# Attention heads of a decoder layer: transposes replaced by a second product of the scores

## The chip, the core and the metric

The kernel runs on one core of a Trainium2 chip. The core has a matrix engine (PE, or TensorE, which writes only to PSUM), a vector engine (DVE), an activation engine (ACT), a general engine (POOL, which cannot reach PSUM) and a queue engine (SP) that issues transfers. Each works through its own instructions in order and waits on semaphores. The metric is the device time in microseconds (us) of one execution.

## The reference

The input is x (2 sequences of 256 tokens, 128 channels) and a context of 512 tokens per sequence. Three blocks follow each other, each added to its input and then normalised: causal attention with 16 heads of 8 channels, two-way attention with the context, and a feed-forward part with 8 experts. The change touches the first block only:

```
q = _rmsnorm(_rope(q), q_norm_w); k = _rmsnorm(_rope(k), k_norm_w)
attn = jnp.einsum('bqhd,bkhd->bhqk', q, k) * (1.0 / np.sqrt(D))
attn = jax.nn.softmax(jnp.where(causal, attn, -jnp.inf), axis=-1)
out = jnp.einsum('bhqk,bkhd->bqhd', attn, v).reshape(B, T, C)
x = _layernorm(x + out @ w_out.T)
```

## The kernel before, in words

Everything stays in SBUF. Each engine has one program, written out by hand as a list of calls, and this list is the order of the work. Heads are numbered m = 0 to 31, 16 for each sequence b.

**Front.** `project` multiplies x by the weights of q and k, ACT squares, `mean_squares` and `rstd_of` give the norm, `rotate` and `normalise` (DVE) finish q and k. Both are then split into three bf16 pieces: `piece0` and `piece1` on ACT, the rests between them on DVE (q) and on POOL (k). For the first eight heads `rows(p)` copies the pieces into the tiles Q6 and K6 with selecting matmuls and `rows_out`; for the other heads SP writes the pieces to DRAM and reads them back into Q6 and K6, sequence 0 first, and `scores(8)` and `scores(16)` wait for these transfers.

**Heads.** A causal score block of a head is 128x128 and 128x256, so 384 columns. `scores(m)` (PE) makes the negated scores, with the queries on the partitions. `maxes(m)` (DVE, L673) adds the mask, writes the block to `probs` and leaves the row extreme in `nmax`. `exps(m)` (ACT, L426) takes the exponential in place in two instructions. `transposes(m)` (PE, L1122) turns the three 128x128 blocks in fp32, and `trans_out(m)`, on DVE for even m (L682) and on ACT for odd m (L433), copies them to `probsT`. `values(g)` multiplies four heads by the values, with sums of the rows beside them.

**Around the heads.** PE also projects the context (`ctx_k`, `ctx_q`, `ctx_v`). When the 16 heads of a sequence are done, `sums_beside`, `sums` and `attn_norm` divide, `attn_out` projects, `norm1_in` (DVE) takes mean and variance, `rs_norm(0, b)` (POOL) the reciprocal root, `x1_out` (DVE, L711) writes the normalised tokens, and `x_t(0, b)` (PE, L1156) turns them. POOL also splits the weights of the eight experts into two parts (`split_weights`, a cast L341 and a subtraction L342), each after its transfer.

**Warming.** Ahead of `project(0, 0)` PE runs 14 matmuls on a zeroed tile (`warm`), whose results nobody reads.

Of the kernel before, what the change touches and what calls it, by code (L numbers as in the profile page):

```python
# [7 lines left out]
BF16 = mybir.dt.bfloat16  # L8
# [17 lines left out]
NR = 4  # L26
# [17 lines left out]
def post_norm_decoder(nc, xT, x_tok, ctxT, w_qkv, w_out, w_x, small, gating, linear, const_f, const_b, out):  # L44
# [8 lines left out]
    with ctx:  # L53
# [61 lines left out]
        nmax = sb("nmax", [P, M, 2])  # L115
        probs = sb("probs", [P, 4, BLOCKS * P])
# [6 lines left out]
        def after_heads(at, n):  # L123
# [65 lines left out]
        gl, acts = (x[:, :, :].rearrange("p i n -> p (i n)")[:, 0:4 * T].rearrange("p (i n) -> p i n", i=4)  # L189
                    for x in (probs, probsT))  # L190
# [22 lines left out]
        def trans_bank(m):  # L213
            return banks[4 + m % 2]
# [7 lines left out]
            proj vproj sq_done ms_done rs_done rot_done qkn_done p0 p1 p2q p2k r1q r1k rows_mm q_rows k_rows vp_done  # L222
            ctx_mm kv_ev q_ev s_done max_done exp_done t_mm t_done_v t_done_a pv_done sum_done rsum_done attn_done
# [8 lines left out]
        q_saved, k_saved, q6_in, k6_in = ([sem(n + "_%d" % b) for b in range(B)] for n in ("q_saved", "k_saved", "q6_in", "k6_in"))  # L232
        in_gat = [sem("in_gat%d" % i) for i in range(3)]
# [13 lines left out]
        def _(sp):  # L247
# [52 lines left out]
        def _(pool):  # L300
# [22 lines left out]
            for b in range(B):  # L323
                c = slice(b * T, (b + 1) * T)
                pool.wait_ge(S["p0"], 2 * b + 2)
                nc.gpsimd.tensor_tensor(res[:, 1, c], qkn[:, 1, c], piece[:, 1, 0, c], ALU.subtract).then_inc(S["r1k"], 1)
                pool.wait_ge(S["p1"], 2 * b + 2)
                pool.wait_ge(S["r1k"], b + 1)
                nc.gpsimd.tensor_tensor(piece[:, 1, 2, c], res[:, 1, c], piece[:, 1, 1, c], ALU.subtract).then_inc(S["p2k"], 1)
# [22 lines left out]

            split_weights(0)
            rs_norm(0, 0)
            for n in range(1, 8):
                split_weights(n)
# [10 lines left out]
        def _(act):  # L367
# [33 lines left out]
            def piece1(i, b):  # L401
                c = slice(b * T, (b + 1) * T)
                act.wait_ge(S[("r1q", "r1k")[i]], b + 1)
# [17 lines left out]
            def exps(m):  # L421

                act.wait_ge(S["max_done"], m + 1)
                for t, cols in enumerate((slice(0, P), slice(P, 3 * P))):
                    p = probs[:, m % 4, cols]
                    ins = A(p, p, ACT.Exp, scale=-1.0, bias=nmax[:, m, t:t + 1])  # L426
                ins.then_inc(S["exp_done"], 1)

            def trans_out(m):
# [3 lines left out]
                A(probsT[:, m % 8, :], trans_bank(m)[:, 0:BLOCKS * P], ACT.Copy).then_inc(S["t_done_a"], 1)  # L433

# [63 lines left out]
            square(0, 1)  # L498
            piece0(0, 0)
            piece0(1, 0)  # L500
            square(1, 1)
            rstd_of(0, 1)
            piece1(0, 0)
            piece1(1, 0)
            rstd_of(1, 1)
            rows_out(0)
            piece0(0, 1)
            piece0(1, 1)
            piece1(0, 1)
# [7 lines left out]
            trans_out(1)  # L517
            exps(3)
            exps(4)
            trans_out(3)  # L520
            for n in range(5, 8):
                exps(n)
            trans_out(5)
            exps(8)
            trans_out(7)
            for n in range(9, 12):
                exps(n)
            trans_out(9)
            exps(12)
            trans_out(11)  # L530
            for n in range(13, 16):
                exps(n)
            trans_out(13)
            ctx_k_out(0)
            trans_out(15)
            exps(16)
# [994 lines left out]
```

## Time and profile before

| | |
|---|---|
| three runs | 132.27, 133.14, 133.22 us, median 133.14 |
| the profiled execution, whole time | 132.67 us |
| its span, first to last instruction | 130.9 us |
| busy in the span | PE 114.9 us (88%), DVE 99.9 (76%), ACT 76.7 (59%), POOL 31.1 (24%) |
| mean granted TensorE clock | 0.95 of full speed |

The span is what the views of the trace show; 1.8 us of the execution's time lie around it. Busy times overlap, since the engines work side by side, and a matmul's recorded duration includes the depth of the pipeline, so the distance between starts is the better price of a matmul.

### The profile page before, as it was taken

What the parts mean: (1) busy time and instruction counts of PE and PEld (TensorE: products, weight loads), DVE (VectorE), ACT (ScalarE), POOL (GpSimd) and SP (SyncE); (2) the same over time, 40 slices, a digit from 0 to 9 for tenths busy, and PEclk for the clock granted to TensorE, in tenths of its full rate; (3) what the DMA queues carried; (4) which work ended last, traced back from release to release, by engine and by line L of the source; (5) the groups of instructions that cost most, each with busy time, mean ns of one, the idle gap of its engine ahead of it and who ended that gap; (6) DMA issues with size and microseconds to landing.
All of it is one profiled execution on the core that took longest, in us unless ns stands there. A gap on an engine that the chain in (4) does not pass through costs nothing.

```text
span 130.9 us, 2790 instructions
## 1 busy us (share of the span) xinstructions
PE 114.9 (88%) x858; PEld 92.4 (71%) x858; DVE 99.9 (76%) x375; ACT 76.7 (59%) x193; POOL 31.1 (24%) x60
## 2 busy tenths in 40 slices
PE   6996599999997659999979988989999999999930
PEld 2484245766546548757678647989999999999930
DVE  4679866789659889989655899966889998664761
ACT  3059787799949957899543536671433853343200
POOL 8702240000003399993002042000042002000011
PEclk9999855599999999999999999999999999999995
DMA  3990124335997205410000000000000000100001
GB/s 76 395 405 10 51 54 112 87 96 143 188 315 259 81 3 153 124 48 0 0 5 3 0 0 0 3 0 3 5 0 0 0 5 0 43 0 5 0 0 40
DMA packets 7398, 8.87 MB, mean 68 GB/s; under 512 B 920, under 2 KB 5336, under 8 KB 7256
## 3 DMA queue, kind: packets, MB, share of 16 engines
q1 hardware_dynamic: 6952, 7.83, 20.1%
q10 hardware_dynamic: 432, 0.87, 1.9%
q8 instruction: 7, 0.11, 0.3%
q14 instruction: 7, 0.06, 0.2%
HBM read 7.55 MB, written 1.15 MB: 66 GB/s over the span
## 4 chain that ended last, share of the span: by engine, by line
PE 65%; DVE 15%; ACT 12%; issue 4%; POOL 1%; POOLq 1%; DVEq 0%; ACTq 0%
PE psum L1022 57%; PE psum L1122 6%; ACT probs L426 4%; DVE x L711 2%; DVE probs L673 2%; ACT probsT L433 1%; DVE probsT L682 1%; DVE attnT L692 1%; PE psum L1156 1%; ACT L581 1%; DVE nm L732 1%; ACT after L459 1%; PE psum L1199 1%; DVE arena L623 1%; ACT Q L419 1%
## 5 line engine op out<-in xcount | busy, mean ns | idle before, releaser
L426 ACT ACTIVATE probs<-probs,nmax 128x128 f32<-128x128 f32 x64 | 24.0, 445 | 2.7 <-DVE nmax L673 2.5
L492 ACT ACTIVATE probs<-psum 128x256 f32<-128x256 f32 x32 | 12.0, 384 | 19.6 <-PE psum L1022 19.6
L673 DVE CUSTOM_DVE_ANT_0 probs<-cf,psum 128x128 f32<-128x128 f32 x64 | 19.1, 349 | 0.9 <-PE psum L1022 0.8
L1022 PE MATMUL psum<-x_hi,gat_hi 128*128 128x256 f32 x64 | 19.8, 309 | 0.0
L849 DVE TENSOR_TENSOR probsT<-psum,probs 128x256 f32<-128x256 f32 x32 | 13.0, 419 | 8.4 <-ACT probs L492 4.2
L1022 PE MATMUL psum<-x_hi,gat_lo 128*128 128x256 f32 x64 | 18.0, 282 | 0.0
L1022 PE MATMUL psum<-x_lo,gat_hi 128*128 128x256 f32 x64 | 18.0, 281 | 0.0
L1022 PE MATMUL psum<-lin_s,probsT 128*128 128x128 f32 x128 | 16.6, 276 | 0.4 <-DVE probsT L849 0.4
L1122 PE MATMUL psum<-cf,probs 128*128 128x128 f32 x96 | 16.4, 294 | 0.5 <-ACT probsT L433 0.4
L335 POOL TENSOR_SCALAR sd<-mv 128x2 f32<-128x2 f32 x6 | 1.3, 220 | 61.8 <-DVE mv L704 35.0
L1022 PEld LDWEIGHTS psum<-lin_s,probsT 128*128 128x128 f32 x128 | 15.5, 192 | 0.5 <-issue 0.5
L1122 PEld LDWEIGHTS psum<-cf,probs 128*128 128x128 f32 x96 | 11.5, 151 | 4.5 <-ACT probs L426 2.6
L1022 PEld LDWEIGHTS psum<-x_lo,gat_hi 128*128 128x128 f32 x64 | 12.1, 190 | 0.1
L1022 PEld LDWEIGHTS psum<-x_hi,gat_hi 128*128 128x128 f32 x64 | 12.1, 189 | 0.1
L1022 PEld LDWEIGHTS psum<-x_hi,gat_lo 128*128 128x128 f32 x64 | 12.1, 188 | 0.0
L682 DVE COPY probsT<-psum 128x384 f32<-128x384 f32 x16 | 8.8, 553 | 3.7 <-PE psum L1122 3.4
L1022 PE MATMUL psum<-K,Q 128*128 128x256 bf16 x64 | 10.3, 276 | 0.8 <-DVE nmax L673 0.8
L342 POOL TENSOR_TENSOR gat_lo<-piece,gat_hi 128x512 fp32r<-128x512 f32 x8 | 10.3, 1288 | 0.6
L341 POOL CAST gat_hi<-piece 128x512 fp32r<-128x512 f32 x8 | 4.9, 614 | 21.8 <-DMA piece<-gating 21.8
L433 ACT ACTIVATE probsT<-psum 128x384 f32<-128x384 f32 x16 | 7.7, 481 | 2.7 <-PE psum L1122 2.4
L836 DVE SCALAR_TENSOR_TENSOR pre<-psum,comb,pre 128x128 f32<-128x128 f32 x28 | 8.4, 344 | 0.7 <-PE psum L1022 0.6
L1022 PEld LDWEIGHTS psum<-K,Q 128*128 128x128 bf16 x64 | 5.7, 107 | 4.3 <-issue 2.2
(150 smaller groups left out, 219.4 us busy)
## 6 DMA issues: line engine op xcount, KB each, us to landing
piece<-gating SPq DMA_DIRECT2D x8, 256.0 KB, 2.9
lin_s<-linear SPq DMA_DIRECT2D x1, 1024.0 KB, 4.7
cb<-const_b SPq DMA_DIRECT2D x1, 672.0 KB, 8.6
cf<-const_f SPq DMA_DIRECT2D x1, 544.0 KB, 5.3
ctxT_s<-ctxT SPq DMA_DIRECT2D x1, 512.0 KB, 7.4
wx_s<-w_x ACTq DMA_DIRECT2D x1, 512.0 KB, 7.5
k_rows<-piece SPq DMA_DIRECT2D x6, 64.0 KB, 2.2
K<-k_rows SPq DMA_DIRECT2D x2, 192.0 KB, 3.9
```

The source lines that it names most:

```text
L341: link(nc.gpsimd.tensor_copy(gat_hi[:, e, :], raw[:, e % 3, :]))
L342: nc.gpsimd.tensor_tensor(gat_lo[:, e, :], raw[:, e % 3, :], gat_hi[:, e, :].bitcast(F32), ALU.subtract).then_inc(S["w_split"], 1)
L426: ins = A(p, p, ACT.Exp, scale=-1.0, bias=nmax[:, m, t:t + 1])
L433: A(probsT[:, m % 8, :], trans_bank(m)[:, 0:BLOCKS * P], ACT.Copy).then_inc(S["t_done_a"], 1)
L492: A(gl[:, n % 4, :], banks[FBANKS[n % 3]][:, 0:T], ACT.Gelu_apprx_tanh).then_inc(S["gl_done"], 1)
L673: ins = V.tensor_tensor_reduce(out=probs[:, m % 4, cols], in0=mask[:, P * (1 - t):], in1=score_bank(m)[:, cols], scale=1.0, scalar=FORBIDD ...
L682: V.tensor_copy(probsT[:, m % 8, :], trans_bank(m)[:, 0:BLOCKS * P]).then_inc(S["t_done_v"], 1)
L711: V.tensor_scalar(dst[:, t, :], pre[:, t, :], mv[:, i, t, 0:1], rs_ln[:, i, t:t + 1], ALU.subtract, ALU.mult).then_inc(S[done], 1)
L836: V.scalar_tensor_tensor(out=pre[:, t, :], in0=banks[DOWN[m % 2]][:, (t % 2) * P:(t % 2 + 1) * P], scalar=comb[:, t, e:e + 1], in1=(pre if ...
L849: V.tensor_tensor(acts[:, n % 4, :], banks[FBANKS[n % 3]][:, T:2 * T], gl[:, n % 4, :], ALU.mult).then_inc(S["act_done"], 1)
L1022: return nc.tensor.matmul(out, lhsT, rhs, start=start, stop=stop, **kw)
L1122: ins = nc.tensor.transpose(trans_bank(m)[:, i * P:(i + 1) * P], probs[:, m % 4, i * P:(i + 1) * P], ident)
```

## The change

A head no longer goes through exponentials in SBUF and a transpose. PE computes the scores a second time with the keys on the partitions (`turned`, 384 columns in bf16), into the PSUM bank where the transposes went. The row maximum still comes from the scores with the queries on the partitions; `maxes` now writes its block to a bf16 tile that nobody reads, and leaves the maximum in `rmax`. POOL adds mask and maximum into a bf16 block of 384 columns (`shift_of`), and PE adds this block, multiplied by the identity, to the turned scores in the same bank (`shift`, three matmuls of 128 columns). One exponential of 384 columns (`exps`) then goes from PSUM straight to `probsT`. `transposes` and both `trans_out` are gone.

```diff
+            def shift_of(m):
+                pool.wait_ge(S["max_done"], m + 1)
+                if m >= 4:
+                    pool.wait_ge(S["t_mm"], m - 3)
+                for t, cols in enumerate((slice(0, P), slice(P, 3 * P))):
+                    ins = nc.gpsimd.tensor_scalar(shifts[:, m % 4, cols], constf("mask")[:, P * (1 - t):], rmax[:, m, t:t + 1], None, ALU.add)
+                ins.then_inc(S["shift_done"], 1)
...
             def exps(m):
-                act.wait_ge(S["max_done"], m + 1)
-                for t, cols in enumerate((slice(0, P), slice(P, 3 * P))):
-                    p = probs[:, m % 4, cols]
-                    ins = A(p, p, ACT.Exp, scale=-1.0, bias=nmax[:, m, t:t + 1])
-                ins.then_inc(S["exp_done"], 1)
-
-            def trans_out(m):
                 act.wait_ge(S["t_mm"], m + 1)
                 if m >= 8:
                     act.wait_ge(S["pv_done"], m // 4 - 1)
-                A(probsT[:, m % 8, :], trans_bank(m)[:, 0:BLOCKS * P], ACT.Copy).then_inc(S["t_done_a"], 1)
+                A(probsT[:, m % 8, :], turned_bank(m)[:, 0:BLOCKS * P], ACT.Exp, scale=-1.0).then_inc(S["exp_done"], 1)
...
             def maxes(m):
-                    ins = V.tensor_tensor_reduce(out=probs[:, m % 4, cols], in0=mask[:, P * (1 - t):], in1=score_bank(m)[:, cols],
-                                                 scale=1.0, scalar=FORBIDDEN, op0=ALU.add, op1=ALU.min,
-                                                 accum_out=nmax[:, m, t:t + 1])
+                    ins = V.tensor_tensor_reduce(out=masked[:, m % 2, cols], in0=mask[:, P * (1 - t):], in1=score_bank(m)[:, cols],
+                                                 scale=-1.0, scalar=-FORBIDDEN, op0=ALU.add, op1=ALU.max,
+                                                 accum_out=rmax[:, m, t:t + 1])
...
+            def fill(bank, n):
+                if bank == 0:
+                    pe.wait_ge(rot_done[0], 1)
+                for _ in range(n):
+                    mm(banks[bank][:, 0:T], warm[:, 0:P], warm[:, 0:T])
...
+            def turned(m):
+                if m >= 2:
+                    pe.wait_ge(S["exp_done"], m - 1)
+                o = turned_bank(m)
+                mm(o[:, 0:T], K6[:, h // 2, q0:q0 + P], Q6[:, h, q0:q0 + T], stop=False, skip_group_check=True)
+                mm(o[:, T:3 * P], K6[:, h // 2, q0 + P:q0 + T], Q6[:, h, q0 + P:q0 + T], start=False, stop=False, skip_group_check=True)
+
+            def shift(m):
+                pe.wait_ge(S["shift_done"], m + 1)
+                o = turned_bank(m)
                 for i in range(BLOCKS):
-                    ins = nc.tensor.transpose(trans_bank(m)[:, i * P:(i + 1) * P], probs[:, m % 4, i * P:(i + 1) * P], ident)
+                    ins = mm(o[:, i * P:(i + 1) * P], shifts[:, m % 4, i * P:(i + 1) * P], identb, start=False, skip_group_check=True)
                 ins.then_inc(S["t_mm"], 1)
...
+            fill(3, 13)
+            fill(3, 14)
             project(0, 0)
             project(1, 0)
             mean_squares(0, 0)
+            mean_squares(1, 0)
+            fill(0, 6)
             v_project()
-            mean_squares(1, 0)
```

The lists of calls of all engines are written anew. The first place is the start of PE's program (MATMUL rows; `warm` is the zeroed tile, `arena,cf` is `mean_squares`, `wqkv_s,xT_s` is `v_project`). Before:

```order
L1022 MATMUL psum<-warm 128x480 x6
L1022 MATMUL psum<-xT_s,wqkv_s 128x256 [waits in_wqkv,in_x]
L1022 MATMUL psum<-xT_s,wqkv_s 128x256 x3
L1022 MATMUL psum<-arena,cf 128x256 [waits sq_done,in_cf]
L1022 MATMUL psum<-wqkv_s,xT_s 128x128 x4
L1022 MATMUL psum<-arena,cf 128x256 [waits sq_done]
```

And now:

```order
L984 MATMUL psum<-warm 128x480 x6
L984 MATMUL psum<-warm 128x256 x27
L984 MATMUL psum<-xT_s,wqkv_s 128x256 [waits in_wqkv,in_x]
L984 MATMUL psum<-xT_s,wqkv_s 128x256 x3
L984 MATMUL psum<-arena,cf 128x256 [waits sq_done,in_cf]
L984 MATMUL psum<-arena,cf 128x256 [waits sq_done]
L984 MATMUL psum<-warm 128x256 [waits rot_done_0]
L984 MATMUL psum<-warm 128x256 x5
L984 MATMUL psum<-wqkv_s,xT_s 128x128 x4
```

So 27 matmuls of 256 columns stand ahead of the first projection, the mean square of k no longer stands behind `v_project`, and 6 more such matmuls stand ahead of that. In the same part of the program `normalise(1, 0)` and `rest1(0)` now stand ahead of `v_in` on DVE, and the pieces of sequence 0 ahead of the squares of sequence 1 on ACT.

The second place is POOL's program from head 23 on. Before, the splits of the weights (L341, L342) and the reciprocal roots (L335, L336) were nearly all there was:

```order
L341 CAST gat_hi<-piece 128x512 [waits in_gat0]
L342 TENSOR_TENSOR gat_lo<-piece,gat_hi 128x512 [waits chain_p]
L335 TENSOR_SCALAR sd<-mv 128x2 [waits mv_done0]
L336 TENSOR_TENSOR rs_ln<-sd,nhalf 128x2 [waits chain_p]
L341 CAST gat_hi<-piece 128x512 [waits in_gat1]
```

Now (L340 is `shift_of`, L353 and L354 are the split, L347 and L348 are `rs_norm`):

```order
L340 TENSOR_SCALAR shifts<-cf,rmax 128x256
L353 CAST gat_hi<-piece 128x512 [waits in_gat0]
L354 TENSOR_TENSOR gat_lo<-piece,gat_hi 128x512 [waits chain_p]
L340 TENSOR_SCALAR shifts<-cf,rmax 128x128 [waits t_mm,max_done]
L340 TENSOR_SCALAR shifts<-cf,rmax 128x256
L340 TENSOR_SCALAR shifts<-cf,rmax 128x128 [waits t_mm,max_done]
L340 TENSOR_SCALAR shifts<-cf,rmax 128x256
L347 TENSOR_SCALAR sd<-mv 128x2 [waits mv_done0]
L348 TENSOR_TENSOR rs_ln<-sd,nhalf 128x2 [waits chain_p]
```

Twenty-four heads' blocks now stand ahead of the first split. One further split stands behind head 28, one behind head 29, and the last five behind head 31, ahead of `rs_norm(0, 1)`.

The third place is PE's program around heads 11 to 13. Each head has a pair of `scores` (`K,Q`), a pair of `turned` (`Q,K`) and three of `shift` (`cb,shifts`):

```order
L984 MATMUL psum<-K,Q 128x256 [waits max_done]
L984 MATMUL psum<-K,Q 128x128
L984 MATMUL psum<-Q,K 128x256 [waits exp_done]
L984 MATMUL psum<-Q,K 128x128
L984 MATMUL psum<-cb,shifts 128x128 [waits shift_done]
L984 MATMUL psum<-cb,shifts 128x128 x2
L984 MATMUL psum<-probsT,VP 32x256 [waits exp_done]
L984 MATMUL psum<-probsT,VP 32x256 x3
L984 MATMUL psum<-probsT,VP 32x128 x4
```

Where PE waited for `exp_done` ahead of a transpose, it now waits for `exp_done` ahead of `turned`, because the bank must be free, and for POOL's `shift_done` ahead of `shift`.

## Rows read from the trace of the kernel before

**Rows 1.** The page: granted TensorE clock in 40 slices of the span, in tenths.

```profile
PEclk9999855599999999999999999999999999999995
```

**Rows 2.** Windows by stage: length, busy us (instructions) per engine, PEclk, DMA.

```profile
core 0: us, PE busy (x) PEld busy (x) DVE busy (x) ACT busy (x) POOL busy (x), PEclk, DMA share, GB/s
12.00:15.00 3.00, 1.22 (x8) 0.79 (x8) 2.93 (x9) 2.42 (x7) 1.47 (x2) 1.00 0.13 33
15.50:25.50 10.00, 9.26 (x44) 5.74 (x45) 6.67 (x32) 8.07 (x23) 1.34 (x2) 0.50 0.30 79
72.00:125.50 53.50, 52.13 (x402) 48.63 (x400) 42.42 (x147) 24.64 (x60) 5.42 (x14) 1.00 0.01 4
```

**Rows 3.** The page, costliest groups: line, engine, out<-in, shapes, count | busy, mean ns.

```profile
L426 ACT ACTIVATE probs<-probs,nmax 128x128 f32<-128x128 f32 x64 | 24.0, 445 | 2.7 <-DVE nmax L673 2.5
L673 DVE CUSTOM_DVE_ANT_0 probs<-cf,psum 128x128 f32<-128x128 f32 x64 | 19.1, 349 | 0.9 <-PE psum L1022 0.8
L335 POOL TENSOR_SCALAR sd<-mv 128x2 f32<-128x2 f32 x6 | 1.3, 220 | 61.8 <-DVE mv L704 35.0
L682 DVE COPY probsT<-psum 128x384 f32<-128x384 f32 x16 | 8.8, 553 | 3.7 <-PE psum L1122 3.4
L433 ACT ACTIVATE probsT<-psum 128x384 f32<-128x384 f32 x16 | 7.7, 481 | 2.7 <-PE psum L1122 2.4
```

**Rows 4.** Timeline of PE, three places: start, us, instructions.

```profile
27.50 0.67 PE L1022 MATMUL psum<-K,Q 128*128 128x256 bf16 x6
...
53.17 0.34 PE L1022 MATMUL psum<-K,Q 128*128 128x256 bf16 x2
53.35 0.50 PE L1122 MATMUL psum<-cf,probs 128*128 128x128 f32 x3
53.68 0.33 PE L1022 MATMUL psum<-K,Q 128*128 128x256 bf16 x2
...
71.81 0.38 PE L1156 MATMUL psum<-cf,x 128*128 128x128 f32 x2
```

**Rows 5.** Timeline of POOL: a memset, and the splits of the weights.

```profile
2.81 1.81 POOL L313 MEMSET VP<- 128x2048 f32 x1
...
46.41 0.61 POOL L341 CAST gat_hi<-piece 128x512 fp32r<-128x512 f32 x1
47.11 1.28 POOL L342 TENSOR_TENSOR gat_lo<-piece,gat_hi 128x512 fp32r<-128x512 f32 x1
48.32 0.61 POOL L341 CAST gat_hi<-piece 128x512 fp32r<-128x512 f32 x1
```

**Rows 6.** Timeline around the pieces of sequence 0: start, us, engine.

```profile
10.41 0.61 DVE L654 COPY VP<-psum 128x64 f32<-128x64 f32 x4
10.94 0.47 DVE L632 SCALAR_TENSOR_TENSOR arena<-arena,sm_s 128x256 f32<-128x256 f32 x1
...
13.64 0.67 POOL L329 TENSOR_TENSOR piece<-res,piece 128x256 bf16<-128x256 f32 x1 [0.83 <-ACT piece L404]
```

**Rows 7.** Timeline of the SP queue: start, us, issues.

```profile
11.89 0.71 SPq L264 DMA_DIRECT2D q_pieces<-piece  x1
...
20.91 0.79 SPq L279 DMA_DIRECT2D K<-k_rows  x2
```

**Rows 8.** The page, DMA issues: out<-in, queue, count, KB each, us to landing.

```profile
K<-k_rows SPq DMA_DIRECT2D x2, 192.0 KB, 3.9
```

**Rows 9.** Timeline of DVE, four places.

```profile
38.66 0.28 DVE L673 CUSTOM_DVE_ANT_0 probs<-cf,psum 128x128 f32<-128x128 f32 x1
...
46.79 1.67 DVE L711 TENSOR_SCALAR x<-pre,mv,rs_ln 128x128 f32<-128x128 f32 x2
...
69.57 0.25 DVE L704 BATCH_NORM_AGGREGATE mv<-stats 128x2 f32<-128x6 f32 x2
...
70.97 0.60 DVE L711 TENSOR_SCALAR x<-pre,mv,rs_ln 128x128 f32<-128x128 f32 x2 [1.15 <-POOL rs_ln L336]
```

**Rows 10.** Timeline of ACT, the last copy of a turned head.

```profile
60.91 0.49 ACT L433 ACTIVATE probsT<-psum 128x384 f32<-128x384 f32 x1
```

More of the change, by code:

```diff
@@ L592, in _ @@
             table(gelu_set)
-            for n in range(14, 32):
+            for n in range(21, 32):
                 gelu(n)
@@ L1129, in values @@
                     pe.wait_ge(S["vp_done"], 2)
-                for m in range(4 * g, 4 * g + 4):
-                    pe.wait_ge(*transposed(m))
+                pe.wait_ge(S["exp_done"], 4 * g + 4)
                 half, i = g % 4 // 2, g % 2
@@ L1290, in _ @@
             mean_squares(0, 1)
+            rows(0)
             mean_squares(1, 1)
-            rows(0)
+            scores(0)
+            turned(0)
+            scores(1)
             rows(1)
-            scores(0)
-            scores(1)
-            rows(2)
+            turned(1)
             scores(2)
             scores(3)
-            transposes(0)
+            shift(0)
+            rows(2)
+            shift(1)
+            turned(2)
+            shift(2)
+            scores(4)
             rows(3)
-            scores(4)
@@ L1314, in _ @@
+            shift(7)
+            turned(8)
             scores(11)
-            transposes(7)
+            turned(9)
+            values(1)
+            shift(8)
+            shift(9)
             scores(12)
-            transposes(8)
-            values(1)
-            transposes(9)
-            transposes(10)
-            for n in range(13, 16):
-                scores(n)
-            transposes(11)
-            transposes(12)
+            scores(13)
+            turned(10)
+            shift(10)
@@ L1325, in _ @@
+            scores(14)
+            turned(11)
+            shift(11)
+            scores(15)
+            turned(12)
+            shift(12)
             values(2)
-            transposes(13)
+            turned(13)
+            shift(13)
+            turned(14)
             ctx_k(0)
-            transposes(14)
-            transposes(15)
+            shift(14)
             ctx_q(0)
+            turned(15)
+            shift(15)
+            ctx_v(0)
+            values(3)
             scores(16)
+            turned(17)
@@ L1359, in _ @@
             values(5)
+            shift(24)
+            turned(25)
+            shift(25)
             scores(28)
-            transposes(25)
+            turned(26)
             scores(29)
-            transposes(26)
+            turned(27)
+            shift(26)
+            scores(30)
+            shift(27)
+            x_t(0, 0)
+            turned(28)
+            shift(28)
+            scores(31)
+            turned(29)
+            values(6)
+            v_char(0)
+            qk_char(0)
@@ L1364, in _ @@
+            shift(29)
+            turned(30)
+            ctx_k(1)
+            turned(31)
+            s1(0)
             s2(0)
-            scores(30)
-            transposes(27)
-            scores(31)
-            s1(0)
+            shift(30)
+            shift(31)
             s1(1)
-            transposes(28)
-            ctx_k(1)
-            transposes(29)
-            transposes(30)
             s2(1)
-            transposes(31)
-            values(6)
             values(7)
+            ctx_q(1)
```

433 lines of the change are left out of this document (201 added, 232 removed).

## The prediction

> **What bounds the kernel now.** I read the granted clock over the span first, then windows by stage, then the groups, then the timelines of the engines around the heads.
>
> The clock row [rows 1] shows one weak stretch. From 12.0 to 15.0 us PE was busy for 1.22 of 3.0 us; from 15.5 to 25.5 it then ran at 0.50, which is 1.2 of 2.4 GHz, and was busy 9.26 of 10.0 us [rows 2]. This is where the first eight heads lie. Afterwards the clock is full to the end.
>
> From 72.0 to 125.5 us PE is busy 52.1 of 53.5 us [rows 2]. That part is bound by PE, its matmuls stay the same, and so whatever moves its start moves the end. The point that I follow is `x_t(0, 1)`, at 71.81 us [rows 4]: behind it stands the same PE work in both kernels.
>
> In the heads ACT is the engine with most to do. A head costs it two exponentials of 445 ns on average and half a copy of 481 ns [rows 3], 1.13 us by durations. DVE pays two L673 of 349 ns and half a copy of 553 ns [rows 3], 0.97 us. Starts lie closer than durations say, as everywhere here: two POOL instructions overlap by 0.07 us (47.11 + 1.28 against 48.32 [rows 5]). The first sequence took from `scores(8)`, at 27.50 us [rows 4], to the first `maxes` of the second sequence, at 38.66 [rows 9]. From there to `x_t(0, 1)` it took 33.15 us.
>
> **What the change does, part by part.** ACT: two exponentials and half a copy become one instruction of 384 columns from PSUM; the copy of the same form took 481 ns [rows 3]. ACT has 0.65 us a head less. DVE loses the half copy, 0.28 us a head. The new output type of L673 I cost at nothing, since DVE has room for it.
>
> PE: one pair of `scores` starts 0.18 us ahead of what follows (53.17 to 53.35), and three fp32 transposes take 0.33 us (53.35 to 53.68) [rows 4]. `turned` has the columns of `scores`, 0.18 us; `shift` has 384 columns too, in three pieces, between 0.18 us (by columns) and 0.33 us (as the transposes). I take 0.20. A head costs PE 0.05 us more, 1.6 us over 32 heads, which lies in PE's waits in the heads.
>
> POOL: this is the price that decides. The trace has no `tensor_scalar` of this size. It has one of 2 columns, 220 ns [rows 3], a memset of 2048 columns in 1.81 us (0.88 ns each), a cast of 512 in 0.61 us and a subtraction with two inputs of 512 in 1.28 us [rows 5]. Lower bound: 220 ns plus the cast's slope above that, (614 - 220)/510 = 0.77 ns, gives 317 + 416 ns for the two blocks, less 0.14 overlap: 0.59 us a head. Upper bound: the two-input rate, (1285 - 220)/510 = 2.1 ns, gives 485 + 753 - 140 = 1.10 us. `shift_of` has one tensor input, like cast and memset; by the memset's 0.88 ns it is 0.64 us, and with a little for its semaphore I take 0.70.
>
> The Trainium skill, GPSIMD Engine Reference, § Performance versus the Vector engine, has about 1.8 cycles an element at 1.2 GHz as the good case of a software loop, with 769 ns for 512 elements. The cast here needs 614 ns, so the trace is faster than this for one operation; by that figure a head would be an estimated 0.87 us on POOL and the whole change about nothing. It is the second rival below, whose price comes from rows.
>
> Start: 27 matmuls of 256 columns stand ahead of `project(0, 0)`, which PE now starts as soon as it has finished warming (6.11 us [rows 4]). At 0.18 us for 384 columns each takes 0.12 us, together +3.2 us; nothing hides them, since everything waits for this projection. Given back: `normalise(1, 0)` started at 10.94, right after four of `v_in`'s copies begun at 10.41 [rows 6]; these are now behind it, and the mean square of k no longer waits for `v_project`. With the squares of sequence 1 out of ACT's way I count 0.65 us by the time the first pieces are ready. So SP's first issue moves from 11.89 [rows 7] to about 14.4, +2.5. SP's queue is then limited by its own issues: the transfers into K6 were issued at 20.91 over 0.79 us [rows 7] and took 3.9 us to land [rows 8], so at about 25.4, and now at 27.9.
>
> First sequence: heads 0 to 7 need no transfer. They start near 18.3 as before, and pass by 27 at either clock. `scores(8)` starts at 28.0, +0.5. Eight heads at POOL's 0.70 us, with 0.8 before the first and the two context projections and `values(3)` on PE behind the last, put the first `maxes` of sequence 1 at 38.0 instead of 38.66: **-0.7** in all.
>
> Second sequence: I follow POOL's queue. It begins 0.6 us after that `maxes`, at 38.6. Up to the moment when it is free for `rs_norm(0, 1)` it has 16 heads at 0.70 (11.2), eight splits at 1.91 (46.41 to 48.32 [rows 5], 15.3) and `rs_norm(0, 0)` (1.0): 27.5 us, to 66.1. The root takes 1.0 and `x1_out` 0.6 [rows 9], so `x_t(0, 1)` stands at 67.8. The other chain to this point ends at nearly the same time: mean and variance came at 69.82 [rows 9], 8.4 us after the last copy of a turned head at 61.40 [rows 10]. POOL passes head 31 at 38.6 + 11.2 + three splits 5.7 + 1.0 = 56.5, its exponential is done at 57.2, plus 8.4 is 65.6, 0.5 us before POOL is free. From 71.81 to 67.8 is **-4.0**, which includes the -0.7.
>
> Clock: between its projections and `scores(2)` PE still waits for ACT and POOL. I count 2.2 us of work in the five us from 15.4; before the clock fell last time PE had been about as idle. If it falls, heads 3 to 7 run at half rate and `scores(8)` comes up to 1.5 us after its transfer. I take **+0.8**.
>
> Sum: 132.67 - 4.0 + 0.8 = 129.5 us against the profiled execution, which lies 0.5 below the median of 133.14. I predict 130.0.
>
> **Rivals.**
> (a) POOL is the bound, and the change is slower. POOL's price counts 8 times in the first sequence and 16 times in the second. Each 0.1 us a head costs 2.4 us, and from 0.70 + 3.2/24 = 0.83 us a head on nothing is gained. At the upper bound, 1.10 us, it adds 9.6: 139.6. For it: POOL needs 2.1 ns an element for two inputs. Against: cast and memset. 10%.
> (b) POOL at the middle of the bounds, 0.85 to 0.88 us: it adds about 4, 134. Nothing in the trace excludes it, for neither cast nor memset does arithmetic. 20%.
> (c) The clock falls a second time, or stays low. The low stretch held 9.26 us of PE work that takes 4.6 at full clock [rows 2]; another such stretch costs up to 4.6 us, 131.5 to 134.6. For it: PE waits for K6's transfer for a microsecond or more. Against: after the low stretch it never fell again [rows 1]. 10%.
> (d) The chain of a head, DVE, POOL, PE, ACT, is longer than before, and PE's fixed order lets `scores` wait behind `shift`. At 0.1 us a head for 24 heads: 132 to 133. For it: `x1_out` needed 1.67 us beside POOL's splits and 0.60 alone [rows 9], and it now lies beside more POOL work. 7%.
> (e) Better than forecast: the clock stays full and POOL needs 0.60; then the other chain decides, 0.5 us earlier, and the first sequence ends 0.8 earlier: 127 to 128. 13%.
>
> **How the numbers follow.** The forecast, 128 to 131.8, holds 40%. About 1% is what a measurement of this kernel can tell from no change, so the limits are 131.8 and 134.5. Faster: forecast 40, (e) 13, a little of (c) and of (d) 4, together 57%. Within 1%: half of (b), most of (d), some of (c), together 20%. Slower: (a), half of (b), the rest, 23%. The range from 126.8 to 135.3 leaves out (a) and the edges of (b) and (e), some 17%.
>
> **What would show it.** The group of `shift_of` at 290 to 500 ns a piece, 0.70 us from head to head (0.83 is the turning point). `project(0, 0)` about 3 us later; SP's first issue near 14.4; `scores(8)` waiting for a transfer and starting near 28; the first `maxes` of sequence 1 near 38.0; POOL without gaps up to 66 us and `rs_norm(0, 1)` straight behind the last split; `x_t(0, 1)` at 67.8 to 68.6; from there to the end the same distance as before. I would be wrong if POOL's pieces are over 0.4 and 0.6 us, if DVE or PE rather than POOL sets the pace of the heads, or if the low clock lies elsewhere.

## The result, and the profile after

The changed kernel took 152.24, 153.62, 158.07 and 158.13 us (median 155.84), the kernel before 133.18 (median) in the same runs. Both kernels have executions in a slower state, and so every ratio compares the others alone, a median is over all of them, and the traces of e2, e4, e8, e11, e13 and e14 are of executions in that state (e2's took 140.04 us where others took 137.4 to 137.7). The ratio is 1.151, 95% interval 1.144 to 1.157. It is slower, and far outside the range. The profiled execution took 152.24 us with a span of 150.3, so the comparison with [rows 1 to 10] is 152.24 against 132.67: +19.6 us.

The page of the changed kernel: engines, the granted clock in 40 slices, and the chain that ended last.

```profile
PE 124.7 (83%) x955; PEld 95.4 (63%) x955; DVE 93.4 (62%) x359; ACT 62.7 (42%) x145; POOL 78.9 (52%) x124
...
PEclk9999975589999857965999999999999999999995
...
PE 44%; POOL 30%; DVE 10%; issue 10%; ACT 3%; POOLq 1%; DVEq 0%; ACTq 0%
```

POOL is busy half of the span only, but stands for 30% of the chain. The clock, which fell once in [rows 1], now falls three times. Two of the falls (52 to 58 us, and 66 to 72) lie in the second sequence.

The groups of POOL with shapes apart (count | busy us, mean ns):

```profile
L340 POOL TENSOR_SCALAR shifts<-cf,rmax 128x256 bf16<-128x256 f32 x32 | 29.8, 932 | 0.0
L340 POOL TENSOR_SCALAR shifts<-cf,rmax 128x128 bf16<-128x128 f32 x32 | 19.6, 613 | 3.6 <-DVE rmax L668 3.5
```

The two pieces of a head take 613 and 932 ns. POOL's timeline shows how they stand in a row, and what follows them:

```profile
19.95 4.49 POOL L340 TENSOR_SCALAR shifts<-cf,rmax 128x128 bf16<-128x128 f32 x6
24.40 0.68 POOL L332 TENSOR_TENSOR piece<-res,piece 128x256 bf16<-128x256 f32 x1
25.05 19.36 POOL L340 TENSOR_SCALAR shifts<-cf,rmax 128x128 bf16<-128x128 f32 x26
47.95 2.09 POOL L340 TENSOR_SCALAR shifts<-cf,rmax 128x128 bf16<-128x128 f32 x3 [3.54 <-DVE rmax L668]
...
89.74 0.22 POOL L347 TENSOR_SCALAR sd<-mv 128x2 f32<-128x2 f32 x1 [1.22 <-DVE mv L692]
```

Thirteen heads in 19.36 us are **1.49 us a head** (19.36/26 x 2). That is the price on which the prediction rested: 0.70 taken, 1.10 as the upper bound. Who waits for whom, over the whole span:

```profile
ACT probsT L455 <- PE psum L984: 29.1, 27, 2.5
...
PEld psum L984 <- POOL shifts L340: 19.5, 23, 1.5
DVE masked L668 <- PE psum L984: 18.2, 13, 3.0
PE psum L984 <- POOL shifts L340: 12.4, 16, 1.2
```

POOL holds PE, and PE in its fixed order holds DVE and ACT. Windows of the changed kernel (length, busy us per engine, PEclk, DMA share, GB/s), to be held against [rows 2]:

```profile
20.50:31.00 10.50, 9.58 (x66) 5.64 (x67) 5.06 (x28) 4.69 (x11) 10.50 (x16) 0.52 0.36 94
...
48.00:88.50 40.50, 30.55 (x244) 20.09 (x244) 21.53 (x90) 15.55 (x36) 39.75 (x50) 0.83 0.11 33
91.40:146.00 54.60, 52.40 (x402) 48.90 (x402) 43.05 (x152) 24.04 (x60) 5.56 (x14) 1.00 0.01 4
```

In the second sequence POOL is busy 39.75 of 40.5 us. From 91.4 on everything is as in [rows 2], only later. The places that the prediction had named, on PE and DVE (`K,Q` at 31.42 is `scores(8)` and its neighbours; L668 at 47.23 is the first of `maxes(16)`; L735 is `pairs(0)`, L687 the sum ahead of mean and variance):

```profile
8.37 1.89 PE L984 MATMUL psum<-xT_s,wqkv_s 128*128 128x256 f32 x8
...
31.42 0.66 PE L984 MATMUL psum<-K,Q 128*128 128x256 bf16 x6
...
91.47 0.44 PE L1138 MATMUL psum<-cf,x 128*128 128x128 f32 x2 [0.56 <-DVE x L699]
```

```profile
44.27 0.75 DVE L654 TENSOR_SCALAR QsT<-psum,sm_s 128x512 f32<-128x512 f32 x1 [4.56 <-PE psum L984]
46.61 0.01 DVE L676 LOAD_MASK_SELECT xT_s<-psum  x1 [1.59 <-PE psum L984]
...
47.23 0.27 DVE L668 CUSTOM_DVE_ANT_0 masked<-cf,psum 128x128 bf16<-128x128 f32 x1
...
83.01 2.30 DVE L735 TENSOR_SCALAR pair_r<-cf,r 128x64 f32<-128x64 f32 x4
```

| place | before | forecast | measured | late against forecast |
|---|---|---|---|---|
| `project(0, 0)` | 6.11 | 9.3 | 8.37 | -0.9 |
| `scores(8)` | 27.5 | 28.0 (28.8 with the clock's term) | 31.4 | +3.4 |
| first `maxes` of sequence 1 | 38.66 | 38.0 | 47.23 | +9.2 |
| `x_t(0, 1)` | 71.81 | 67.8 | 91.47 | +23.7 |
| from there to the end of the span | 59.1 | 59.1 | 58.8 | |

The 23.7 us can be followed along POOL's queue. It began the second sequence at 47.95, 9.3 late. It then took 40.6 us to the end of its splits, at 88.52, where 27.5 were forecast, and 16 heads x (1.49 - 0.70) = 12.6 are nearly all of these 13.1. The last 1.3 lie behind it, where it waited 1.22 us for the mean and variance. The first 9.3 are not so simple: POOL has no gap from 19.95 to 44.41, so its price stands there for all 16 heads of the first sequence and not for the last eight alone, and what was lost by `scores(8)` lies beside this queue, not ahead of it. These are readings of one trace; the experiments take them apart.

### The profile page after: what moved, and what is told of

Read it like the earlier page. It is cut to its first block, busy times and chain, and to the rows that moved or that the text cites. A ratio compares the mean times of both kernels' runs of the same rounds, so it can differ in the third digit from the quotient of the medians.

```text
span 150.3 us, 2978 instructions
## 1 busy us (share of the span) xinstructions
PE 124.7 (83%) x955; PEld 95.4 (63%) x955; DVE 93.4 (62%) x359; ACT 62.7 (42%) x145; POOL 78.9 (52%) x124
## 4 chain that ended last, share of the span: by engine, by line
PE 44%; POOL 30%; DVE 10%; issue 10%; ACT 3%; POOLq 1%; DVEq 0%; ACTq 0%
PE psum L984 43%; POOL shifts L340 27%; DVE pair_r L735 2%; DVE x L699 1%; POOL piece L332 1%; DVE after L727 1%; DVE arena L627 1%; POOL rs_ln L348 1%; ACT piece L428 1%; ACT piece L433 1%; DVE arena L618 1%; POOLq L53 1%; DVE rsum L676 0%; DVE arena L619 0%; DVE nm L720 0%
## 5 line engine op out<-in xcount | busy, mean ns | idle before, releaser
L340 POOL TENSOR_SCALAR shifts<-cf,rmax 128x128 bf16<-128x128 f32 x64 | 47.7, 773 | 3.6 <-DVE rmax L668 3.5
L668 DVE CUSTOM_DVE_ANT_0 masked<-cf,psum 128x128 bf16<-128x128 f32 x64 | 19.1, 350 | 18.2 <-PE psum L984 18.2
L347 POOL TENSOR_SCALAR sd<-mv 128x2 f32<-128x2 f32 x6 | 1.3, 224 | 50.5 <-DVE mv L813 25.8
L455 ACT ACTIVATE probsT<-psum 128x384 f32<-128x384 f32 x32 | 15.6, 490 | 29.3 <-PE psum L984 29.1
L984 PE MATMUL psum<-cb,shifts 128*128 128x128 bf16 x96 | 13.0, 256 | 12.7 <-POOL shifts L340 12.4
L513 ACT ACTIVATE Q<-psum 128x256 f32<-128x256 f32 x32 | 12.0, 384 | 19.9 <-PE psum L984 19.8
L984 PEld LDWEIGHTS psum<-cb,shifts 128*128 128x128 bf16 x96 | 6.8, 109 | 20.8 <-POOL shifts L340 19.5
L839 DVE TENSOR_TENSOR probsT<-psum,Q 128x256 f32<-128x256 f32 x32 | 13.0, 421 | 5.1 <-ACT Q L513 3.0
L984 PE MATMUL psum<-Q,K 128*128 128x256 bf16 x64 | 12.2, 285 | 0.3 <-ACT probsT L455 0.3
L354 POOL TENSOR_TENSOR gat_lo<-piece,gat_hi 128x512 fp32r<-128x512 f32 x8 | 10.3, 1281 | 0.7
L984 PE MATMUL psum<-warm 128*128 128x256 bf16 (+2 forms) x47 | 8.2, 336 | 1.2 <-DVE warm L602 1.2
L984 PE MATMUL psum<-probsT,VP 128*32 128x128 f32 (+1 forms) x128 | 8.5, 393 | 0.4 <-ACT probsT L455 0.4
```

The lines of the kernel that those rows point to most:

```text
L340: ins = nc.gpsimd.tensor_scalar(shifts[:, m % 4, cols], constf("mask")[:, P * (1 - t):], rmax[:, m, t:t + 1], None, ALU.add)
L354: nc.gpsimd.tensor_tensor(gat_lo[:, e, :], raw[:, e % 3, :], gat_hi[:, e, :].bitcast(F32), ALU.subtract).then_inc(S["w_split"], 1)
L455: A(probsT[:, m % 8, :], turned_bank(m)[:, 0:BLOCKS * P], ACT.Exp, scale=-1.0).then_inc(S["exp_done"], 1)
L513: A(gl[:, n % 4, :], banks[FBANKS[n % 3]][:, 0:T], ACT.Gelu_apprx_tanh).then_inc(S["gl_done"], 1)
L668: ins = V.tensor_tensor_reduce(out=masked[:, m % 2, cols], in0=mask[:, P * (1 - t):], in1=score_bank(m)[:, cols], scale=-1.0, scalar=-FORB ...
L839: V.tensor_tensor(acts[:, n % 4, :], banks[FBANKS[n % 3]][:, T:2 * T], gl[:, n % 4, :], ALU.mult).then_inc(S["act_done"], 1)
```

## Experiments

The kernel before took 132.2 to 133.3 us (median) in every group of runs.

**What POOL's price is made of.** `e1_forms`: the kernel before, with 16 instructions added in POOL's idle time, each form at 128 and 256 columns.

> The kernel before, with 16 more POOL instructions in POOL's idle stretch (from about 20 us): blocks of 128x128 and 128x256 in eight forms, whose results nobody uses. It prices the parts of shift_of's instruction. Theory A (arithmetic with one tensor input is slow on POOL as such): tensor_scalar takes about 0.6 and 0.93 us whatever its scalar (column or constant) and its output type, and a copy of the same shapes about 0.25 and 0.37. Theory B (the bf16 output is slow): tensor_scalar into fp32 takes about 0.33 and 0.45 us, and copy and tensor_tensor into bf16 are slow too. Theory C (the scalar read from a column is slow): with a constant it takes about 0.33 and 0.45 us. Theory D (POOL was held up by DVE in the changed kernel): all forms are near 0.33 and 0.45 us here.

132.79 us in its one execution, no slower. POOL's timeline, at 128 columns (L361 is the form of the change, L362 has a constant for its scalar, L363 a cast, L364 two tensor inputs, L365 writes fp32, L366 reads bf16 and multiplies, L367 does two operations), then at 256:

```profile
19.62 0.60 POOL L361 TENSOR_SCALAR x1T<-cf,eps_rms 128x128 bf16<-128x128 f32 x1
20.20 0.53 POOL L362 TENSOR_SCALAR x1T<-cf 128x128 bf16<-128x128 f32 x1
20.67 0.29 POOL L363 CAST x2T<-cf 128x128 bf16<-128x128 f32 x1
20.93 0.45 POOL L364 TENSOR_TENSOR x2T<-cf 128x128 bf16<-128x128 f32 x1
21.37 0.60 POOL L365 TENSOR_SCALAR pre<-cf,eps_rms 128x128 f32<-128x128 f32 x1
22.07 0.61 POOL L366 TENSOR_SCALAR x1T<-cb,eps_rms 128x128 bf16<-128x128 bf16 x1
22.78 0.73 POOL L367 TENSOR_SCALAR pre<-cf,eps_rms 128x128 f32<-128x128 f32 x1
...
23.96 0.93 POOL L361 TENSOR_SCALAR x1T<-cf,eps_rms 128x256 bf16<-128x256 f32 x1
...
26.02 0.73 POOL L364 TENSOR_TENSOR x2T<-cf 128x256 bf16<-128x256 f32 x1
```

Without anything of the change beside it, the form takes 0.60 and 0.93 us: 2.5 ns a column. So theory A holds: neither the output type, nor the input type, nor the neighbours it has in the changed kernel make the price. Two tensor inputs are cheaper than one tensor and a scalar.

`e5_tt` puts that to the test in the changed kernel, all work kept:

```diff
-ins = nc.gpsimd.tensor_scalar(shifts[:, m % 4, cols], constf("mask")[:, P * (1 - t):], rmax[:, m, t:t + 1], None, ALU.add)
+w = cols.stop - cols.start
+ins = G.tensor_tensor(shifts[:, m % 4, cols], constf("mask")[:, P * (1 - t):P * (1 - t) + w], rmax[:, m, t:t + 1].broadcast_to([P, w]), ALU.add)
```

> The change whole, with one edit: the two POOL instructions of a head add the mask to the row maximum as tensor_tensor (the maximum broadcast along the row) in place of tensor_scalar. Same columns, same output type, same neighbours. Theory A (the price lies in the form tensor_scalar): from the first experiment's rows a head costs 0.45 + 0.73 = 1.18 us of POOL and not 1.485, and the 24 to 26 heads that stand on the chain give back 0.30 each, 7.3 to 7.9 us: 144 to 146 us. Theory B (the bf16 mask, the PSUM and SBUF neighbours or another engine's traffic set the price, not the form): a head stays at 1.4 to 1.5 and the time within 1 us of the change's 152 to 153.6.

142.15 us (the two executions in the ratio took 139.88 and 140.99), ratio 1.054 (1.048 to 1.060) to the kernel before. One line gives back 12.5 us. POOL's groups:

```profile
L341 POOL TENSOR_TENSOR shifts<-cf,rmax 128x256 bf16<-128x256 f32 x32 | 20.0, 624 | 0.0
L341 POOL TENSOR_TENSOR shifts<-cf,rmax 128x128 bf16<-128x128 f32 x32 | 12.8, 399 | 8.8 <-DVE rmax L669 8.8
```

399 and 624 ns, even less than in e1, where both inputs were whole tensors. Theory A holds and its size was too small: I had expected 1.18 us a head, and eight heads in a row take 7.46 us, 0.93 each.

**The forecast's own price.** `e2_narrow` gives POOL the 0.70 us that the prediction had assumed, by working on 24 and 44 columns in place of 128 and 256. It leaves out most of the mask and of the maximum.

```diff
-for t, cols in enumerate((slice(0, P), slice(P, 3 * P))):
+for t, cols in enumerate((slice(0, 24), slice(P, P + 44))):
```

> The changed kernel, but shift_of writes only 24 of the first block's 128 columns and 44 of the second's 256; the other columns hold zeros from the start. This leaves out most of the mask and of the row maximum. By the changed kernel's rows (613 and 932 ns) an instruction costs 0.29 us and 2.5 ns a column, so a head needs about 0.70 us on POOL, the price of the forecast. If only that price was wrong: 130 us, the first maxes of sequence 1 near 38, x_t(0,1) near 68. If other steps of the forecast were wrong too (the clock, the waits in PE's order, the start): 133 to 140 us.

137.67 us, ratio 1.035 (1.028 to 1.042). This gives back 15.4 us (137.4 to 137.7 against 152.24 and 153.62), two thirds of the 22.7 between the forecast's 129.5 and the profiled 152.24. So POOL's price was the largest error and not the only one: with it put right the kernel still is 7 us above the forecast and slower than before. In e2's trace POOL's queue of the second sequence takes 27.6 us (44.85 to 72.41), as forecast. But it began 6.2 us late, and at its end POOL waited 5.11 us for the mean and variance: there it no longer set the pace.

**The fills.** `e3_nofill` is the change without its 33 filling matmuls, `e4_before_fill` the kernel before with the 27 ahead of the first projection.

> The changed kernel without its 33 added matmuls on the zeroed tile. If POOL bounds the heads, everything moves with the first projection, which comes 2.3 us earlier, and the time falls by about 2 us, to 150. If the matmuls buy clock that the kernel needs, the time stays or rises by up to 3 us.

> The kernel before with 27 matmuls of 256 columns on the zeroed tile ahead of its first projection, nothing else. Forecast's step: the start is exposed, +2.3 to +3.2 us, 135.5 to 136.3. Rival: the low clock in the first heads goes away and gives it back: 132 to 134.

e3: 152.05 us, ratio 1.141 (1.133 to 1.149), where the change had 1.151; the intervals overlap, so what the fills cost in the changed kernel is not settled by it. e4: 135.43 us, ratio 1.018 (1.013 to 1.024). The fills cost 2.4 us in the kernel before, and in e4's trace the clock fell all the same, some 4 us later.

**Splits beside DVE.** In e2's trace `pairs(0)` took 3.00 us beside POOL's splits. `e6_narrow_late` moves POOL's splits (the same work is left out as in e2):

```diff
-for n in range(3, 8): split_weights(n)
+split_weights(3); split_weights(4)
 rs_norm(0, 1)
+split_weights(5)
 rs_norm(1, 0)
 rms2(0)
+split_weights(6); split_weights(7)
```

> As the narrow one (POOL adds mask and maximum on only 24 and 44 of the 128 and 256 columns, so most of the mask and of the maximum is left out), with POOL's queue behind head 31 put in another order: splits 3 and 4, rs_norm(0,1), split 5, rs_norm(1,0), split 6, 7, in place of five splits ahead of both. Theory C (the pairs of layer norm, 2.30 to 3.00 us where before had 0.74, are slow since DVE runs them beside POOL's splits, which are slow too, and PE's clock falls for lack of work behind them): the splits and pairs(0) no longer overlap or overlap less, pairs(0) is 0.7 to 1.2 us, the clock stays at full through the stretch of the second attention, and the time is 132 to 135 us against 137.4. Theory D (the stretch is slow for the late start of the rest alone, or the splits meet the pairs just as much): pairs(0) stays above 2 us, 136.5 to 138.

137.4 us, ratio 1.033 (1.030 to 1.036): unchanged, in theory D's range, but not by its mechanism, since `pairs(0)` is fast again. DVE's timeline and the windows behind it:

```profile
66.08 0.74 DVE L740 TENSOR_SCALAR pair_r<-cf,r 128x64 f32<-128x64 f32 x4
...
72.52 1.95 DVE L704 TENSOR_SCALAR x<-pre,mv,rs_ln 128x128 f32<-128x128 f32 x2 [1.16 <-POOL rs_ln L350]
```

```profile
72.00:75.00 3.00, 1.09 (x6) 0.67 (x5) 2.45 (x4) 1.55 (x2) 2.31 (x3) 0.95 0.00 0
75.00:78.00 3.00, 3.00 (x9) 2.37 (x9) 1.49 (x5) 0.47 (x1) 0.00 (x0) 0.50 0.00 0
```

`pairs(0)` is back at 0.74 us, and `x1_out(1)`, which now stands beside split 5, takes 1.95 where it took 0.60 [rows 9]. PE has 1.09 us of work in those 3 us, and the clock is at 0.50 behind it. So theory C is right in that splits slow what DVE has beside them, and my edit moved the collision instead of taking it away. What the collision costs is not shown by this pair: e2's trace is of an execution of 140.04 us, and there is none of one at 137.4 to 137.7. e6 also shows where the rest of the forecast's error arises at POOL's assumed price: `scores(8)` stands at 31.55, the first `maxes` of sequence 1 at 42.91 and `x_t(0, 1)` at 74.53, so 4.9 of 6.7 us are lost before the second sequence.

**Heads shared by three engines.** `e8_three` keeps all work: POOL makes the first block by `tensor_tensor`, ACT the second, one head ahead of its exponential, with splits as in e6. `e9_three_nofill` is the same without fills.

```diff
+def shift_a(m):
+    act.wait_ge(S["max_done"], m + 1)
+    if m >= 4: act.wait_ge(S["t_mm"], m - 3)
+    A(shifts[:, m % 4, P:3 * P], constf("mask"), ACT.Identity, bias=rmax[:, m, 1:2]).then_inc(S["shift_done_a"], 1)
```

> The change whole, nothing left out; POOL makes only the first block of 128 columns (as tensor_tensor), ACT makes the second of 256 columns one head ahead of its exponentials, and POOL's splits stand late as in the kernel above. If POOL's pace is what the change pays (Theory A): POOL has 0.45 us a head and waits for the others; ACT has 0.49 to 0.55 more a head, about 1.25 in all as far as its rows go (0.49 for an exponential, 0.2 to 0.25 for each sum's part), so the pace of the heads falls from 1.485 to about 0.9 to 1.05 and the time to 134 to 139. If something else in the change holds the pace (PE's doubled scores, the semaphores between four engines): it stays above 1.2 us a head and the time above 143.

> The kernel above without the 33 filling matmuls ahead of the first projection and between the first scores. The fills cost 2.4 us where they were added to the kernel before. If they buy nothing here either: 2 to 3 us less than the kernel above, 131 to 137. If they keep the clock up in the first heads: same or more than the kernel above.

e8: 143.03 us (141.03 and 142.62 in the ratio), ratio 1.064 (1.056 to 1.073), above its range. e9: 140.06, ratio 1.051 (1.048 to 1.053), above its range too; the fills cost 1.8 us here by the ratios, a little less than expected. Where nothing else held them the heads followed each other at 0.77 us; the time goes elsewhere, so POOL's pace was no longer what was left. In e9's trace, too, `x1_out(1)` takes 1.95 us beside a split.

**Splits between the heads.** `e10_three_inter` is e9 with the eight splits spread over heads 15 to 31; `e11_light_inter` has POOL's part nearly free (24 and 44 columns by `tensor_tensor`; most of mask and maximum left out) with the same spread; `e12_light_inter_nofill` is that without fills.

```diff
+split_weights(0)   # behind shift_of(15); the others behind 17, 19, 21, 24, 27, 29 and 31
```

> All work kept. POOL makes the first block, ACT the second, no fills (140.06 us with the weight splits behind the heads). Now the eight splits stand between the heads 15 to 31 in POOL's queue, one after every second head, as POOL has 0.4 us of work a head there. Theory C (the rest of the second sequence is slowed by splits that stand beside DVE's pairs or its normalise, 1.43 us for two where 0.6 is usual, and by the clock that falls behind it): no splits after head 31, so these rows are short again, PE's clock stays at full, and 2.0 to 3.5 us go: 136.5 to 138. Theory D (splits in the heads delay the shifts by up to 2 us each and cost as much there): 139.5 to 141.

> POOL's part made as light as it goes: 24 and 44 columns in the form tensor_tensor (most of the mask and of the maximum is left out), about 0.35 us a head in place of 0.69, and the eight splits between the heads. PE's, ACT's and DVE's instructions are those of the change, the fills too. It gives what the change would be worth if POOL's part cost nearly nothing. Theory E (POOL was all that was wrong in the forecast): 130, at most 132. Theory F (the fills, 2.4 us where added to the kernel before, and the doubled scores in the stretch where PE's clock is at 0.50 and PE busy to 100% cost it as much as ACT gives back): 133.5 to 135.5.

> The kernel above without the 33 filling matmuls; again most of the mask and of the maximum is left out. Theory F: 2 to 3 us less than the kernel above, 131 to 133, so the change with a free POOL and no fills is worth 0 to 2 us. Theory E: 127.5 to 129.5.

140.6, 142.09 and 139.51 us; ratios 1.058 (1.052 to 1.064), 1.060 (1.052 to 1.067) and 1.050 (1.043 to 1.058). With POOL's part nearly free the kernel is slower than e2. The waits of e11 from 40 to 70 us, and two windows of e12:

```profile
POOL gat_hi L355 <- DMA piece<-gating: 7.6, 1, 7.6
PEld psum L998 <- POOL shifts L342: 5.9, 5, 3.5
PE psum L998 <- POOL shifts L342: 4.6, 3, 3.3
```

```profile
41.00:44.00 3.00, 0.34 (x3) 0.17 (x3) 0.40 (x4) 0.00 (x0) 2.67 (x7) 1.00 0.23 86
...
47.00:50.00 3.00, 2.21 (x18) 1.23 (x19) 1.88 (x9) 1.19 (x3) 2.89 (x7) 0.50 0.37 113
```

In e11 the first split waited 7.6 us for its weights, until 45.62, and the shifts of heads 16 and 17 stood behind it; head 16 had its maxima at 43.8 and its shift at 47.5, so 3.7 us of the wait held up the heads. In e12 it is the same at 39.8 and 43.2: PE has 0.34 us of work from 41 to 44, and the clock is at 0.50 from 47 to 53. Later each pair of heads stood behind a split of 1.9 us. Theory D holds for this order, and neither E nor F was tested by e11 and e12, as they added this cost of their own.

**The boundary of the sequences.** In the kernel before, `scores(16)` and `(17)` stand ahead of `values(3)` and `ctx_v(0)` on PE, and `maxes(16)` ahead of the shuffle of the sums on DVE. In the changed one both stand behind. `e16_before_order` gives the kernel before the changed order:

```diff
             ctx_q(0)
+            ctx_v(0)
+            values(3)
             scores(16)
             scores(17)
-            values(3)
             scores(18)
-            ctx_v(0)
...
+            sums_beside(0)
             maxes(16)
             maxes(17)
-            sums_beside(0)
```

> The kernel before with the order of the changed one at this place alone: ctx_v(0) and values(3) ahead of scores(16), and the shuffle of the sums ahead of maxes(16). Theory F: scores(16) moves from 37.8 to 40 and DVE waits, 1 to 2 us more, 134.3 to 135.3. Theory G: within 0.5 us of the kernel before, 132.8 to 133.8.

136.83 us, ratio 1.032 (1.026 to 1.039): 4.3 us for a few lines in another order, more than twice what I expected. DVE's timeline and two windows of e16:

```profile
40.35 0.72 DVE L688 STREAM_SHUFFLE xT_s<-psum 128x512 f32<-128x512 f32 x1
40.97 0.27 DVE L673 CUSTOM_DVE_ANT_0 probs<-cf,psum 128x128 f32<-128x128 f32 x1
```

```profile
48.00:51.00 3.00, 1.49 (x21) 0.96 (x22) 2.75 (x11) 1.78 (x5) 2.89 (x4) 0.91 0.01 3
51.00:54.00 3.00, 3.00 (x16) 3.00 (x16) 1.53 (x6) 0.83 (x3) 2.84 (x4) 0.52 0.36 121
```

The first `maxes` moves from 38.66 [rows 9] to 40.97, which is 2.3 us. Then PE is half idle from 48 to 51, and the clock falls to 0.52, which it did not do there in [rows 1]. It is at 0.50 once more from 71 to 74, which [rows 1] does not have either. `x_t(0, 1)` comes at 76.79, 5.0 later.

`e13_narrow_order` (e2), `e14_three_order` (e9) and `e15_tt_order` (e5) take that order back in the changed kernel, all without fills.

> The narrow kernel (POOL at the 0.69 us a head that the prediction assumed, most of mask and maximum left out; 137.4 to 137.7 us) without the 33 fills and with the first heads of the second sequence put back where the kernel before has them: PE runs scores(16) and scores(17) ahead of ctx_v(0) and values(3), and DVE maxes(16) and maxes(17) ahead of the shuffle of the sums. Theory F (what is wrong besides POOL's price is the fills and this place in the lists, where DVE waits 3.0 and 1.35 us): fills 2.4, order 1.5 to 2.1, so 133 to 133.8. Theory G (the place in the lists costs nothing, since the transfers for head 16 or POOL decide): only the fills go, 135 to 135.5.

> All work kept: POOL the first block, ACT the second, no fills, late splits (140.06 us), with the order of heads 16 and 17 as in the kernel above. Theory F: 1.5 to 2.1 less, 138 to 138.5. Theory G: 139.5 to 140.5.

> All work kept: both blocks on POOL as tensor_tensor (142.15 us, fastest 139.9), no fills, and the order of heads 16 and 17 as above. POOL bounds the second sequence here, so what it starts earlier it ends earlier. Theory F: fills 2.4 and order 2, so 136 to 138. Theory G: only the fills, 138 to 139.7.

e15: 137.05 us (137.03 to 137.19), ratio 1.034 (1.029 to 1.039), in theory F's range. With all work kept it is the fastest version of the change: over 15 us below it, 4.5 above the kernel before. e14 differs from e9 in this order alone. It took 137.93, 140.46, 141.16 and 141.64 us where e9 had 139.62 to 140.26, so one execution agrees with theory F and three are above theory G: a gain from the old order is not shown there. e13 took 133.2 once, as theory F had it, and 136.19 to 136.88 three times, above both theories. The run at 133.2 had a mean granted clock of 0.947, the others 0.914 to 0.915. The trace is of one of these, and its windows show where its clock goes:

```profile
63.69 2.97 DVE L737 TENSOR_SCALAR pair_r<-cf,r 128x64 f32<-128x64 f32 x4
```

```profile
65.00:68.00 3.00, 1.28 (x6) 1.29 (x7) 2.91 (x5) 0.86 (x2) 2.84 (x4) 0.80 0.00 1
68.00:71.00 3.00, 3.00 (x15) 3.00 (x16) 0.62 (x1) 0.00 (x0) 0.53 (x1) 0.50 0.00 0
```

`pairs(0)` beside POOL's splits takes 2.97 us, PE has 1.3 us of work meanwhile, and the clock is at 0.50 from 68 us on. e15 has the same collision without that fall:

```profile
67.89 2.31 DVE L736 TENSOR_SCALAR pair_r<-cf,r 128x64 f32<-128x64 f32 x4
```

```profile
68.00:71.00 3.00, 1.92 (x18) 1.68 (x17) 3.00 (x6) 2.00 (x4) 2.84 (x4) 1.00 0.26 89
71.00:74.00 3.00, 3.00 (x25) 2.90 (x25) 1.81 (x5) 0.00 (x0) 2.35 (x3) 1.00 0.00 0
```

PE waited less there. That the fall makes the difference between 133.2 and 136.3 in e13 fits the mean clocks and is not shown, as there is no trace of the execution at 133.2; nor does a run tell why executions differ. What e13 and e15 gain over e2 and e5 is the order and the fills together.

## Why the prediction was wrong, by its own steps

The forecast was 129.5 us against the profiled execution, which took 152.24: 22.7 more.

- **POOL: wrong, and the step that decided.** "Upper bound: the two-input rate ... gives 1.10 us" was no bound, and "I take 0.70" was less than half. I had ranked the forms by their tensor inputs: one input like a cast or memset, so nearer to 0.64 than to 1.10. Measured are 1.49 us for `tensor_scalar` and 0.93 for `tensor_tensor`; arithmetic on one tensor and a scalar is slower than on two tensors. By e2 this price is 15.4 of the 22.7 us, and e5, with 0.56 us a head less, gives back 12.5. Rival (a) had the mechanism (10%), but not the size: its count of 24 heads makes 24 x 0.79 = 18.9, more than e2 gives back, since at the assumed price other chains end later than POOL's queue. That heads 0 to 7 "pass by 27" failed as well: POOL was busy without a gap from 19.95 and ended head 7 at about 32.5, and in e2's trace at 31.4, so not for its price alone. The Trainium skill, GPSIMD Engine Reference, § Performance versus the Vector engine, gave 1.8 cycles an element as the good case, an estimated 0.87 us a head; the measured slope of 2.5 ns a column is an estimated 3 cycles at the 1.2 GHz of the Trainium skill. Its figure was nearer than mine, and still too low for this form, so the measurement decides.
- **Prices on PE, DVE and ACT in the heads: right.** An exponential of 384 columns from PSUM takes 0.49 us; L668 with its bf16 output costs what L673 cost (0.28 and 0.42 us); `scores`, `turned` and `shift` start 0.17 us apart at full clock (50.99, 51.17, 51.33 on PE), where I had 0.20 for `shift`.
- **Start: right to a microsecond.** `project(0, 0)` at 8.37 where I had 9.3, SP's first issue at 13.59 (14.4), the transfer into K6 issued at 22.67 (23.4). That nothing hides the fills is shown by e4 for the kernel before.
- **Clock, "I take +0.8": too small.** `scores(8)` came at 31.4, not 28.8, which is 2.6 us. From 20.5 to 31.0 PE was busy 9.58 of 10.5 us at 0.52: the low stretch is as long as in [rows 2] but begins 5 us later, and PE works through the doubled scores of the first heads in it. POOL's price is not the reason, as `scores(8)` came at 31.55 in e6 and 32.45 in e5, nor are the fills: from `project(0, 0)` to `scores(8)` it takes 21.4 us in the kernel before, 23.1 in the changed one and 23.3 without fills in e3. That it is the doubled work at the low clock is read from PE's busy time, and no run took it away alone.
- **First `maxes` at 38.0: the price of the place was in it, its effect was not.** I had counted the context projections and `values(3)` behind the last head, 3.6 us, but had taken this as given, not as an edit of the change. e16 shows that the edit alone costs the kernel before 4.3 us. How much of the missing "-4.0" it explains stays open, since the old order gave no clear gain from e9 to e14.
- **"The other chain" at 65.6: its length right, its start wrong.** Mean and variance came 8.3 us after the last exponential in e6 (8.4 assumed), but that exponential ended at 63.1, not 57.2, for the reasons above. And both chains meet POOL's splits: rival (d) had named `x1_out` at 1.67 us beside splits [rows 9], at 7%, without the clock that can fall behind it.
- **Rival (c), a second fall of the clock: happened,** twice in the changed kernel, as its mechanism said, with PE waiting; "after the low stretch it never fell again" was a fact about a kernel in which PE waited less.
- **From `x_t(0, 1)` to the end: right.** 58.8 us against 59.1.

With POOL at my price, without fills and with the old order, the best run (e13, 133.2) only reaches the kernel before, and the other three do not. That the change takes 0.65 us a head from ACT is true and brought no time in any run here. Why is in part argued: ACT is 12% of the chain that ended last in the kernel before, PE 65%:

```profile
PE 65%; DVE 15%; ACT 12%; issue 4%; POOL 1%; POOLq 1%; DVEq 0%; ACTq 0%
```

## What to carry to other kernels

A bound for an operation that the trace lacks must rest on the same form of instruction, not on a neighbour with "more inputs"; where no row has it, the range has to say so, or one cheap run in idle time (e1) settles it beforehand. When lists of calls are written anew, check each place where one phase hands over to the next: which independent work stood ahead of the first instruction of the new phase, and does it still. An in-order engine that gets a part in every step of a pipeline turns all its other work, and the transfers which that waits for, into stalls of the pipeline.

## What the runs showed of the hardware

- On POOL, `tensor_scalar` costs 0.60 us at 128 columns and 0.93 at 256 with fp32 and bf16 alike, in and out; a constant scalar saves 0.08, a second operation adds 0.13 and 0.23; `tensor_tensor` takes 0.45 and 0.73, and with a broadcast second input 0.40 and 0.62; a cast 0.29 and 0.40.
- DVE's fp32 `tensor_scalar` from SBUF to SBUF slows up to four times beside POOL's splits (four `pairs` from 0.74 us to 2.31 in e15 and 2.97 in e13, two of `x1_out` from 0.60 to 1.95), while DVE's `maxes`, which read PSUM and the mask, keep 0.28 and 0.42 us. The Trainium skill, SBUF — State Buffer, § SBUF: two separate sides, has it that an operation of GpSimd and one of DVE in a two-port mode lock each other out for a whole instruction. That fits: single `pairs` took up to 1.27 us, the length of a split's subtraction.
- The cost of such a stall can be more than its length. After the waits shown for e6, e16 and e13 the next window stood at a granted clock of 0.50 to 0.52, 1.2 of 2.4 GHz. It is no certain consequence: it did not happen in e15, and the kernel before had a wait of PE too, after which its clock stayed at full:

```profile
45.00:48.00 3.00, 1.29 (x20) 0.77 (x20) 2.96 (x14) 2.49 (x7) 2.41 (x4) 1.00 0.11 39
48.00:51.00 3.00, 2.48 (x21) 2.35 (x22) 2.31 (x8) 1.27 (x4) 2.84 (x5) 1.00 0.31 87
```
